# Moving a scattered write of routed tokens within GpSimd's program, with one semaphore a tile

### What does this kernel compute?

```python
h = tok(x, W, b)                      # patches @ W.T + b: 32 x 576 x 256
h = h + attn(layernorm(h), ...)
h = h + ffn(layernorm(h), ...)

def attn(x):
    xk, xv, xr = (x * m + shifted(x) * (1 - m) for m in mixes)
    k = exp(clip(xk @ Wk, -60, 30)); v = xv @ Wv; r = xr @ Wr
    wkv = einsum('tu,buc->btc', decay, k * v)
    return (sigmoid(r) * wkv / cumsum(k, axis=1)) @ Wo

def ffn(f):
    p = softmax(relu(f @ router_w1 + b1) @ router_w2 + b2)
    top_w, top_i = top_k(p, 2); gates = softmax(top_w)
    # three dense layers of each expert on all tokens; the two chosen are taken
    return sum(take(expert(f), top_i) * gates)
```

### Which lines change?

In `STEPS` the scatters move and nothing else changes its place: tiles 0 and 1 stay where they were, 2 and 3 follow closely; on GpSimd these four come right behind `difference 0`, with no other step of GpSimd among them. Tiles 4 and 5 come behind `root1` of group 1, `low_keys 0` and `low_sum 2`; tile 6 behind `low_half 0`, tile 7 behind `low_half 1`, tile 8 behind `low_sum 4`. Each tile gets a semaphore of its own: ScalarE waits for the tile's own before every `norm2_high`, VectorE and SyncE wait for all nine.

```diff
     ("positions", 0), ("clip_keys", 5),
...
-    ("sums", 3), ("embedded", 5), ("scatter", 2), ("values", 7), ("stats1", 3), ("stats1", 4), ("stats1", 5),
-    ("values", 8), ("clip_keys", 7), ("scatter", 3), ("denominators", 3), ("exp_keys", 7), ("decayed", 2),
-    ("one_plus", 5), ("invert", 2), ("mixed_high", 0), ("scatter", 4), ("sums", 4), ("mean1", 3), ("embed", 6),
-    ("mean1", 4), ("mean1", 5), ("clip_keys", 8), ("denominators", 4), ("scatter", 5), ("times_values", 7),
-    ("variance1", 1), ("weigh", 2), ("invert", 3), ("project", 0), ("root1", 1), ("decayed", 3), ("low_keys", 0),
-    ("invert", 4), ("norm1", 3), ("weighed_high", 2), ("embedded", 6), ("norm1", 4), ("transpose", 3), ("scatter", 6),
-    ("sums", 5), ("exp_keys", 8), ("stats1", 6), ("norm1", 5), ("embed", 7), ("residual", 0), ("times_values", 8),
-    ("denominators", 5), ("low_sum", 2), ("stats2", 0), ("scatter", 7), ("mixed", 2), ("weigh", 3), ("sums", 6),
-    ("transposed", 3), ("invert", 5), ("transpose", 4), ("decayed", 4), ("transposed", 4), ("scatter", 8),
-    ("mixed_high", 1), ("transpose", 5), ("embedded", 7), ("embed", 8), ("denominators", 6), ("weighed_high", 3),
...
+    ("times_values", 6), ("mixed", 1), ("sums", 3), ("embedded", 5), ("scatter", 2), ("scatter", 3), ("values", 7),
...
+    ("weigh", 2), ("invert", 3), ("project", 0), ("root1", 1), ("decayed", 3), ("low_keys", 0), ("invert", 4),
+    ("norm1", 3), ("weighed_high", 2), ("embedded", 6), ("norm1", 4), ("transpose", 3), ("sums", 5), ("exp_keys", 8),
+    ("stats1", 6), ("norm1", 5), ("embed", 7), ("residual", 0), ("times_values", 8), ("denominators", 5),
+    ("low_sum", 2), ("scatter", 4), ("scatter", 5), ("stats2", 0), ("mixed", 2), ("weigh", 3), ("sums", 6),
...
+    ("low_half", 0), ("scatter", 6), ("mean1", 6), ("mixed_high", 2), ("weigh", 4), ("invert", 6), ("low_sum", 3),
+    ("decayed", 5), ("difference", 1), ("mean2", 0), ("embedded", 8), ("stats1", 7), ("weighed_high", 4),
+    ("stats1", 8), ("project", 1), ("mean1", 7), ("mean1", 8), ("weigh", 5), ("low_half", 1), ("scatter", 7),
...
+    ("sums", 7), ("variance2", 0), ("mixed", 4), ("root2", 0), ("decayed", 7), ("low_sum", 4), ("scatter", 8),
...
-        scat = sig("rows_out", 2 * TILES, 16)
+        scat = [sig(f"rows_out{t}", 2, 16) for t in range(TILES)]
...
-            wait(sp, scat, pairs - 1)
+            for s in scat:
+                wait(sp, s, pairs - 1)
...
             def norm2_high(q, t):
                 wait(act, y2_ready, q, t)
-                if t == 0:
-                    wait(act, scat, q - 1)
+                wait(act, scat[t], q - 1)
...
                 if not isinstance(q, int) or q:
-                    wait(dve, scat, q - 1)
+                    for s in scat:
+                        wait(dve, s, q - 1)
                 v.tensor_copy(posu[:], posf[:]).then_inc(pos_ready.sem, 1)
...
                     g_.indirect_dma_start(lists, bass.IndirectOffsetOnAxis(ap=posu[:, i, n:n + 1], axis=0),
-                                          row[:, n, :], None).then_inc(scat.sem, 16)
+                                          row[:, n, :], None).then_inc(scat[n].sem, 16)
```

More of the change, by code:

```diff
@@ L55 @@
 STEPS = [
[L56 to L85, removed]
@@ L86 @@
-    ("embedded", 4), ("times_values", 5), ("mixed", 0), ("scatter", 1), ("times_values", 6), ("mixed", 1),
-    ("sums", 3), ("embedded", 5), ("scatter", 2), ("values", 7), ("stats1", 3), ("stats1", 4), ("stats1", 5),
-    ("values", 8), ("clip_keys", 7), ("scatter", 3), ("denominators", 3), ("exp_keys", 7), ("decayed", 2),
-    ("one_plus", 5), ("invert", 2), ("mixed_high", 0), ("scatter", 4), ("sums", 4), ("mean1", 3), ("embed", 6),
-    ("mean1", 4), ("mean1", 5), ("clip_keys", 8), ("denominators", 4), ("scatter", 5), ("times_values", 7),
@@ L96 @@
-    ("mixed_high", 1), ("transpose", 5), ("embedded", 7), ("embed", 8), ("denominators", 6), ("weighed_high", 3),
-    ("transposed", 5), ("low_half", 0), ("mean1", 6), ("mixed_high", 2), ("weigh", 4), ("invert", 6), ("low_sum", 3),
-    ("decayed", 5), ("difference", 1), ("mean2", 0), ("embedded", 8), ("stats1", 7), ("weighed_high", 4),
-    ("stats1", 8), ("project", 1), ("mean1", 7), ("mean1", 8), ("weigh", 5), ("low_half", 1), ("project", 2),
-    ("variance1", 2), ("mixed", 3), ("weighed_high", 5), ("decayed", 6), ("residual", 1), ("mixed_high", 3),
@@ L101 @@
[L101 to L105, removed]
@@ L106 @@
-    ("norm2", 2), ("low_sum", 6), ("transpose", 8), ("norm2_high", 0), ("norm2_high", 1), ("norm2_low", 0),
-    ("mixed_high", 4), ("norm2_low", 1), ("residual", 4), ("norm2_high", 2), ("transposed", 8), ("residual", 5),
[2 rows of a table removed]
+    ("embed", 0), ("embed", 1), ("route_transpose", 0), ("project_late", 6), ("project_late", 7), ("residual_late", 6),
+    ("embedded", 0), ("receptance", 0), ("residual_late", 7), ("embedded", 1), ("route_transposed", 0),
+    ("project_late", 8), ("clip_receptance", 0), ("route_transpose", 1), ("residual_late", 8), ("exp_receptance", 0),
@@ new lines @@
+    ("values", 0), ("stats2_late", 6), ("route_transposed", 1), ("stats2_late", 7), ("one_plus", 0), ("mean2_late", 6),
+    ("route_transpose", 2), ("mean2_late", 7), ("values", 1), ("clip_keys", 0), ("route_transposed", 2),
+    ("stats2_late", 8), ("mean2_late", 8), ("router", 0), ("variance2_late", 2), ("stats1", 0), ("root2_late", 2),
+    ("stats1", 1), ("receptance", 1), ("mean1", 0), ("router_relu", 0), ("mean1", 1), ("difference_late", 2),
+    ("clip_keys", 1), ("exp_keys", 0), ("logits", 0), ("exp_keys", 1), ("receptance", 2), ("add_logit_bias", 0),
@@ new lines @@
+    ("times_values", 0), ("norm2_late", 6), ("norm2_late", 7), ("route_transpose", 3), ("mixed_late", 6),
+    ("norm2_high_late", 6), ("values", 2), ("route_transposed", 3), ("norm2_low_late", 6), ("mixed_late", 7),
+    ("route_transpose", 4), ("mixed_high_late", 6), ("embed", 2), ("clip_receptance", 1), ("route_transposed", 4),
+    ("low_keys_late", 2), ("clip_keys", 2), ("norm2_late", 8), ("times_values", 1), ("norm2_high_late", 7),
+    ("norm2_high_late", 8), ("clip_receptance", 2), ("mixed_high_late", 7), ("norm2_low_late", 7), ("mixed_late", 8),
@@ new lines @@
+    ("low_half_late", 4), ("route_transpose", 5), ("receptance", 3), ("mixed_high_late", 8), ("values", 3),
+    ("route_transposed", 5), ("clip_receptance", 3), ("low_half_late", 5), ("exp_keys", 2), ("embedded", 2),
+    ("times_values", 2), ("router", 1), ("exp_receptance", 1), ("stats1", 2), ("exp_receptance", 2), ("clip_keys", 3),
+    ("receptance", 4), ("router_relu", 1), ("exp_receptance", 3), ("receptance", 5), ("clip_receptance", 4),
+    ("exp_keys", 3), ("one_plus", 1), ("mean1", 2), ("logits", 1), ("variance1", 0), ("one_plus", 2),
@@ new lines @@
+    ("times_values", 3), ("values", 4), ("root1", 0), ("clip_receptance", 5), ("one_plus", 3), ("add_logit_bias", 1),
+    ("norm2_low_late", 8), ("norm1", 0), ("sums", 0), ("clip_keys", 4), ("route_transpose", 6), ("denominators", 0),
+    ("decayed", 0), ("route_transposed", 6), ("invert", 0), ("route_transpose", 7), ("sums", 1),
+    ("route_transposed", 7), ("transpose", 0), ("route_transpose", 8), ("transposed", 0), ("values", 5),
+    ("route_transposed", 8), ("denominators", 1), ("exp_receptance", 4), ("router", 2), ("exp_receptance", 5),
@@ new lines @@
+    ("weigh", 0), ("invert", 1), ("one_plus", 4), ("decayed", 1), ("router_relu", 2), ("norm1", 1), ("logits", 2),
+    ("norm1", 2), ("transpose", 1), ("add_logit_bias", 2), ("embed", 3), ("weighed_high", 0), ("top2", 0),
+    ("transposed", 1), ("low_sum", 0), ("exp_keys", 4), ("times_values", 4), ("exp_logits", 0), ("rank", 0),
+    ("second", 0), ("values", 6), ("weigh", 1), ("exp_second", 0), ("transpose", 2), ("sums", 2), ("gates", 0),
+    ("weighed_high", 1), ("embedded", 3), ("embed", 4), ("low_sum", 1), ("transposed", 2), ("difference", 0),
@@ new lines @@
+    ("positions", 0), ("clip_keys", 5), ("scatter", 0), ("clip_keys", 6), ("embed", 5), ("exp_keys", 5),
+    ("denominators", 2), ("exp_keys", 6), ("embedded", 4), ("times_values", 5), ("mixed", 0), ("scatter", 1),
+    ("times_values", 6), ("mixed", 1), ("sums", 3), ("embedded", 5), ("scatter", 2), ("scatter", 3), ("values", 7),
+    ("stats1", 3), ("stats1", 4), ("stats1", 5), ("values", 8), ("clip_keys", 7), ("denominators", 3), ("exp_keys", 7),
+    ("decayed", 2), ("one_plus", 5), ("invert", 2), ("mixed_high", 0), ("sums", 4), ("mean1", 3), ("embed", 6),
@@ new lines @@
+    ("mean1", 4), ("mean1", 5), ("clip_keys", 8), ("denominators", 4), ("times_values", 7), ("variance1", 1),
+    ("weigh", 2), ("invert", 3), ("project", 0), ("root1", 1), ("decayed", 3), ("low_keys", 0), ("invert", 4),
+    ("norm1", 3), ("weighed_high", 2), ("embedded", 6), ("norm1", 4), ("transpose", 3), ("sums", 5), ("exp_keys", 8),
+    ("stats1", 6), ("norm1", 5), ("embed", 7), ("residual", 0), ("times_values", 8), ("denominators", 5),
```

(12 more changed lines are left out.)

### What did one profiled run look like?

The page is one execution under the profiler, slowest core; times in us unless marked ns, Lnnn a source line. Parts: engine busy times, 40 slices in busy tenths (PEclk is TensorE's granted clock), DMA queues, the critical chain, the costliest instruction groups (busy, mean ns, idle before and its releaser), DMA issues. The chain is left out here.

```text
span 2393.1 us, 49523 instructions
## 1 busy us (share of the span) xinstructions
PE 2134.2 (89%) x13792; PEld 1668.3 (70%) x13793; DVE 1698.4 (71%) x4108; ACT 1158.8 (48%) x2367; POOL 1440.9 (60%) x1412
## 2 busy tenths in 40 slices
PE   1699999999999899999999989873699999999996
PEld 1588887887888778878878878651466666666664
DVE  5257877777777768768778777663487777777775
ACT  2235355354453453544544635521366666666664
POOL 0225657557557476575575565742377777777776
PEclk9799999999999999999999989985899999999998
DMA  8844535436336344353373351311477667676665
GB/s 250 202 79 96 141 77 139 115 72 170 102 77 173 85 98 125 77 154 105 73 178 99 79 142 52 138 55 37 137 125 124 121 117 123 123 124 123 124 118 81
DMA packets 207344, 276.90 MB, mean 116 GB/s; under 512 B 17857, under 2 KB 195778, under 8 KB 207042
## 3 DMA queue, kind: packets, MB, share of 16 engines
q1 hardware_dynamic: 149058, 196.49, 32.3%
q0 software_dynamic: 58176, 79.34, 18.6%
HBM read 170.61 MB, written 108.39 MB: 117 GB/s over the span
## 5 line engine op out<-in xcount | busy, mean ns | idle before, releaser
L981 PE MATMUL b_tok<-embed_w,arena 96*128 96x256 f32 (+1 forms) x2304 | 579.6, 410 | 60.3 <-DMA arena<-in_x 51.9
L826 POOL DMA_INDIRECT out_rows<-kv,arena x308 | 500.3, 1624 | 201.7 <-ACT kv L668 104.1
L981 PEld LDWEIGHTS b_tok<-embed_w,arena 96*128 96x128 f32 (+1 forms) x2304 | 539.1, 308 | 77.4 <-issue 54.4
L1718 POOL DMA_INDIRECT expert_lists<-row,posu x288 | 296.0, 1028 | 150.5 <-issue 93.4
L1401 DVE RECIPROCAL gate<-gate 128x288 f32<-128x288 f32 x128 | 246.6, 1937 | 0.5
L1077 PE MATMUL b_w<-dec,kv 128*128 128x288 f32 (+9 forms) x1024 | 242.4, 371 | 1.4 <-DVE gate L1407 1.4
L1684 POOL TENSOR_TENSOR rwl<-gate,rwh 128x288 f16<-128x288 f32 x128 | 97.7, 768 | 222.3 <-ACT rwh L1233 221.9
L1077 PEld LDWEIGHTS b_w<-dec,kv 128*128 128x128 f32 (+1 forms) x1024 | 174.9, 191 | 69.5 <-issue 44.3
L760 DVE CAST k<-arena 128x512 f16<-128x512 f32 x308 | 135.3, 439 | 123.5 <-ACT arena L659 116.6
L762 DVE TENSOR_TENSOR k<-arena,k 128x512 f16<-128x512 f32 x308 | 213.4, 693 | 10.6
L613 PE MATMUL b_proj<-arena,k 128*128 x1848 | 215.9, 274 | 2.3 <-DVE k L760 2.3
(11 more groups left out here) (246 smaller groups left out, 4501.1 us busy)
## 6 DMA issues: line engine op xcount, KB each, us to landing
arena<-in_x SPq DMA_DIRECT2D x96, 576.0 KB, 7.8
arena<-in_x SPq DMA_DIRECT2D x96, 564.0 KB, 14.1
arena<-expert_lists SPq DMA_DIRECT2D x77, 528.0 KB, 4.5
out_rows<-h SPq DMA_DIRECT2D x144, 128.0 KB, 7.5
arena<-expert_packages SPq DMA_DIRECT2D x6, 898.0 KB, 9.0
out_rows<-kv,arena POOLq DMA_INDIRECT x308
arena<-in_ew SPq DMA_DIRECT2D x18, 256.0 KB, 5.9
expert_lists<-row,posu POOLq DMA_INDIRECT x288, 5.0
```

What stands on the lines that cost most here:

```text
L826: nc.gpsimd.indirect_dma_start(out, bass.IndirectOffsetOnAxis(ap=num_b[slot(half, j)][:, t:t + 1].bitcast(U32), axis=0), og_b[j][:, t, :], ...
L981: last = mm(bank_[:, 0:D], arena[0:rows, a:a + (P - 1) * PATCH + 1:PATCH], embed_w[0:rows, j, :], start=(j == 0), stop=(j == QS - 1))
L1718: g_.indirect_dma_start(lists, bass.IndirectOffsetOnAxis(ap=posu[:, i, n:n + 1], axis=0), row[:, n, :], None).then_inc(scat.sem, 16)
```

### How fast was the old version?

| what | value |
|---|---|
| median of 3 runs | 2390.22 us |
| the profiled execution | 2394.99 us, span 2393.1 us |
| TensorE matmul busy | 2134.2 us (89%) |
| VectorE busy | 1698.4 us (71%) |
| GpSimd busy | 1440.9 us (60%) |
| ScalarE busy | 1158.8 us (48%) |
| scatter issues (line 1718), 288 of them | 296.0 us on GpSimd, mean 1028 ns |
| reciprocals of the gate (line 1401), 128 | 246.6 us on VectorE |

### What happened to the run time?

Change in run time: -0.3%.

The changed kernel takes 2383.70 us (median of 8 runs, 2382.81 to 2388.18) against 2391.45 us for the kernel before (8 runs, 2389.89 to 2393.21): a ratio of 0.997, interval 0.9959 to 0.9981. It is faster by 7.75 us, where 42 us were forecast.

A forecast was written before the change was run, and what follows sets the result against it. TensorE was taken to set the first stage's pace. Fourteen iterations at 2.46 us (34 us) and 1.65 us (23 us) gave 57 us, of which 42 were taken: 2348 us, range 2318 to 2380 us.

The forecast's parts named there:

- GpSimd's root1 for group 1 would start 5 us earlier: First stage: eight scatter issues ahead of root1 in place of twelve, so it starts near 928.9 us, not 933.95.
- Both terms of the forecast sum: TensorE's wait for group 1's norm, 14 x 2.46 = 34 us; the slow embedding behind it, 14 x 1.65 = 23 us.
- The 87 us given for an iteration: First stage: TensorE was said to be busy for 82.99 of an iteration's 87 us.
- the 59.7 us of waiting: TensorE's largest repeated first-stage wait, for the transpose of a normalised tile for ScalarE's first norm: 59.7 us over 20 waits.
- nothing else on GpSimd would come later: No later GpSimd step has more issues ahead: 16 for 18 at group 2's root1, 18 for 18 behind the last.
- some of the 57 us would show up as other short waits: Of the 57 us summed over 14 first-stage iterations, 42 us were taken as gain, the rest allowed for other waits.
- an iteration's waits could be summed as time: TensorE's removed wait and embedding slowdown, 2.46 and 1.65 us, were each multiplied by 14 iterations and added as time.
- The strongest way to a slower time: Issues moved into the second half delay low halves and second-norm roots: 2.5 us in 14 iterations, 35 us; 2425 us.

### Why was the prediction right in direction and wrong in size?

The main cause of the measured 7.75 us is the split of the semaphore, which took away two stops of GpSimd of 7.67 and 7.46 us; the new order of the scatters, for which 42 us were forecast, brought 4.1 us by the medians and nothing by the ratios. With the old order and the added waits the kernel took 2401.28 us on one semaphore, 8.6 us more than the kernel before on that chip, and 2387.81 us on nine, 3.7 us less than the kernel before on its chip. So the split is worth 12.2 us, and the added waits take 8.6 us of it back. The order is left with the 4.1 us between 2387.81 and 2383.70 us; the ratios of these two, 0.9971 (interval 0.9958 to 0.9985) and 0.9970 (0.9959 to 0.9981), can't be told apart. That the time fell at all was mostly luck: the forecast had no term for what brought it down.

**That GpSimd's root1 for group 1 would start 5 us earlier** was right. It started 10.95 us into the iteration in place of 16.04, TensorE's wait of 2.46 us for that norm went, and the embedding behind it ran in 3.84 us in place of 5.46. Both terms of the forecast sum, 2.46 and 1.65 us an iteration, were really there at that step. The 87 us given for an iteration were the width of a chosen stretch (it takes 92 to 95 us), and 14.5 of the 59.7 us of waiting belonged to two stops of GpSimd; neither is a term of the sum.

**That nothing else on GpSimd would come later, since at no step more issues lie ahead than before,** and that the gain would therefore stay, is the step that failed. The count was right (16 issues ahead of group 2's root1, 18 before), and it is the wrong measure. TensorE too arrives earlier, and what matters is whether each later delivery moves up as far as TensorE does. It reached group 2's first transpose 3.9 us earlier in the iteration (32.96 us into it in place of 36.86), and group 2's root1 moved by 0.12 us (33.23 in place of 33.35): two of the moved issues stand directly between group 2's variance, ready at 941.03 us, and that root1, at 943.70 us. TensorE waits 2.80 us there, the products behind it take 4.41 us in place of 2.57, and an undisturbed iteration takes 93.61 us in place of 93.34. The reason holds by test: with tile 7's two issues taken away from there the wait fell to 0.51 us.

**That some of the 57 us would show up as other short waits,** taken as 15 us, was far too little: nearly all of it came back. Against the old order with the same semaphores (93.84 us) an iteration is shorter by 0.23 us, 3 us in the 14 for which the 57 were counted. The next wait stands close behind each one removed. With tile 7's issues at the end of the iteration, TensorE waited 1.85 us for the gate's low half behind tile 8's issues, and the kernel took 2381.65 us. Only with both tiles' issues at the end did the time fall, to 2356.89 us, 30.9 us under the old order with the same semaphores. So the forecast's kind of gain exists, and the order given to the scatters missed it by four issues.

**That an iteration's waits could be summed as time** was not good enough either. In the kernel at 2356.89 us TensorE stands idle longer in an iteration than in the changed kernel (4.62 against 3.90 us) and the iteration is shorter (91.75 against 93.41 us). Its longest wait is 1.62 us in place of 2.80, the granted clock stays at 1.00 in place of a mean of 0.96 with a stretch at 0.50 behind the long wait, and the same 556 matmuls take 87.13 in place of 89.51 us. The Trainium skill, in "TensorE: Matmul & The Clock Gate", section "HAM oscillation — how this bites in real kernels", describes a kernel in which a pause that recurs in every tile brings the clock down every time. By that, the trace of the changed kernel agrees: with a wait of 2.80 us in each of 13 iterations the clock fell in all of them. The trace of the kernel before agrees only in part: its wait of 2.46 us stands in every iteration, and in two of the eleven without a stop the clock did not fall. Nor is the longest wait alone what decides: with tile 7's issues at the end the longest was 1.85 us, with one of 1.18 us close ahead of it, and the clock fell in ten of 13 iterations.

**The semaphores were not priced at all.** They do two things that work against each other. The added waits cost 8.6 us: with those waits alone, on the one old semaphore, the kernel took 2401.28 us against 2392.71 us (ratio 1.0033, interval 1.0019 to 1.0047); VectorE stands 0.39 us longer ahead of the row numbers, and the scatters and root1 behind them move by as much. The split takes away the two stops of GpSimd, behind the 113th and the 226th scatter issue: those iterations took 101.82 and 101.68 us where the others took 93.34. Both stops stood in the trace of before, where the wait for "issue" ahead of a scatter shows 7.7 us as its longest, and the 9.8 us that the wait of TensorE had as its longest is one of them; the forecast was worked out from one undisturbed iteration and passed over them.

**The strongest way to a slower time** had the right mechanism: issues moved into the second half hold up what TensorE meets just in time. It was named as an exception with 35 us, and it was the ordinary case, with about as much as had been won.

### What carries over to other kernels?

When work is moved off one delivery on an in-order engine, look at the next delivery in the frame of the engine that waits: it has to move up as far as that engine does, and work must not be put between a value that is just ready and the step that uses it. When the waiting engine is TensorE, look for the longest wait of an iteration, and for waits that lie close together, as well as the sum: here short waits that lay apart cost less than a single long one (91.75 against 93.41 us an iteration). A change of bookkeeping (a semaphore split, a wait more per step) needs a price of its own and, where it is mixed with a change of order, a run of its own.

### What did the runs show of the hardware that was not expected?

GpSimd stopped for 7.1 to 7.7 us behind the 113th and the 226th indirect DMA of the launch in both traces in which all 18 writes of a pair count on one semaphore, and in none of the six in which they count on three or nine. In the kernel before GpSimd's DMA queue moved no packet from 829.2 to 830.8 us, the end of the first stop, nor from 1402.0 to 1403.9 us, the end of the second, as if GpSimd waited until all its earlier transfers were done. Sharing one semaphore among seven tiles did not bring it back; why it happens is not settled.

A tiny instruction can be held by a neighbour: VectorE's variance of 128 x 3 elements takes 0.23 us in the median, and took 2.05 us from 938.98 to 941.03 us in the changed kernel, while GpSimd ran a difference and then a subtraction that ended at 941.00 us. The Trainium skill's "SBUF — State Buffer", section "Who interferes with whom", says that some VectorE instructions share a port pair with GpSimd, and that the second of the two waits until the first is done. The two ends, 0.03 us apart, agree with that; no run here shows which port it is, nor why the variance, begun while the difference ran, was held through the subtraction too.

A wait costs time even when its semaphore has already reached the value: eight more of them took 0.39 us on VectorE, 49 ns each. With all nine on one semaphore, where only the first can have something to wait for, VectorE's idle time ahead of the cast was the same 7.8 us over 14 as with nine semaphores.
